# A graph kernel: comparing degrees between tiles on ScalarE in the first averaging layer

## The diff under test

The long comparisons with earlier tiles leave VectorE (L473) and become Sign passes of ScalarE, like those with later tiles. Both kinds move into layer 0, one after the second and one after the fourth eviction of each tile. Positions are computed at the start of layer 1, the scatter of the records follows there on GpSimd, they are read back at the 17th tile of that layer, and `settle_order`, unchanged, runs after its 19th step. The row of degrees and the signs lie in the memory of `O` and `ATT`.

```diff
@@ rank stage, ScalarE
-                        for t in range(NTILE - 1):
-                            if t >= 2:
-                                act.wait_ge(compared, t - 1)
-                            act.activation(signs[:, t % 2, (t + 1) * P:], drow[:, (t + 1) * P:], ACT.Sign, bias=below[:, t:t + 1],
-                                           accum_out=part[:, 1, t:t + 1]).then_inc(compared, 1)
@@ rank stage, VectorE
                         for t in range(NTILE):
                             mine = drow[:, t * P:(t + 1) * P]
                             deg = cnt[:, t:t + 1]
-                            if t:
-                                s.go(dve.tensor_scalar(junk[:, 0:t * P], drow[:, 0:t * P], deg, 0.0, ALU.is_ge, ALU.add,
-                                                       accum_out=part[:, 0, t:t + 1]))
...
-                        dve.wait_ge(compared, NTILE - 1)
-                        s.link(dve.tensor_tensor(part[:, 1, :], part[:, 1, :], later[:], ALU.add))
-                        s.link(dve.tensor_scalar(part[:, 1, :], part[:, 1, :], 0.5, None, ALU.mult))
-                        s.link(dve.tensor_reduce(posf[:], part[:].rearrange("p a t -> p t a"), AX.X, ALU.add))
-                        s.go(dve.tensor_copy(pos[:], posf[:]))
@@ new functions
+        def compare_tile(act, t, side, compared, n):
+            here = slice(0, t * P) if side == 0 else slice((t + 1) * P, NP)
+            if n >= 2:
+                act.wait_ge(compared, n - 1)
+            act.activation(signs[:, n % 2, here], drow[:, here], ACT.Sign, bias=(up_to, below)[side][:, t:t + 1],
+                           accum_out=part[:, side, t:t + 1]).then_inc(compared, 1)
+        def order_nodes(s, dve):
+            s.link(dve.tensor_tensor(part[:, 0:2, :], part[:, 0:2, :], others[:], ALU.add))
+            s.link(dve.tensor_scalar(part[:, 0:2, :], part[:, 0:2, :], 0.5, None, ALU.mult))
+            s.link(dve.tensor_reduce(posf[:], part[:].rearrange("p a t -> p t a"), AX.X, ALU.add))
+            s.link(dve.tensor_copy(pos[:], posf[:]))
@@ averaging layers, ScalarE, layer 0, after the two copies of eviction m
+                                    if m == 1 and t:
+                                        compare_tile(act, t, 0, compared, next(comparisons))
+                                    if m == 3 and t + 1 < NTILE:
+                                        compare_tile(act, t, 1, compared, next(comparisons))
@@ averaging layers, SyncE
-                                if t == NTILE // 2:
-                                    sp.wait_ge(placed, 16 * NTILE)
-                                    sp.dma_start(node[:], node_tab.rearrange("(t p) c -> p t c", p=P)).then_inc(read_back, 16)
-                            sp.wait_ge(read_back, 16)
...
+                                if layer == 1 and i == 16:
+                                    sp.wait_ge(placed, 16 * NTILE)
+                                    sp.dma_start(node[:], node_tab.rearrange("(t p) c -> p t c", p=P)).then_inc(read_back, 16)
+                            if layer == 1:
+                                sp.wait_ge(read_back, 16)
@@ averaging layers, VectorE
                         if layer == 1:
+                            order_nodes(s, dve)
+                            dve.sem_inc(ordered, 1)
                             dve.memset(A2, 0.0).then_inc(zeroed, 1)
-                            settle_order(s, dve)
...
                             step(s, dve, order[i], layer, sum_ps[:, i % 2, :], freed, updated)
+                            if layer == 1 and i == 18:
+                                dve.wait_ge(read_back, 16)
+                                settle_order(s, dve)
@@ averaging layers, GpSimd
-                        if layer == 0:
+                        if layer == 1:
+                            pool.wait_ge(ordered, 1)
                             place_nodes(pool)
```

More of the change, by code:

```diff
@@ L1 @@
+import itertools
 import math
@@ L195, in build_program @@
         reach = sb("reach", [NBLK, NWINB], F32, l0)
+        drow = O[:].rearrange("p t d -> p (t d)")
+        signs = ATT[:].rearrange("p t d -> p (t d)").bitcast(BF16).rearrange("p (a n) -> p a n", a=2)
+        below = sb("below", [P, NTILE], F32, l0)
+        up_to = sb("up_to", [P, NTILE], F32, l0)
+        others = sb("others", [P, 2, NTILE], F32, l0)
+        part = sb("part", [P, 4, NTILE], F32, l0)
+        posf = sb("posf", [P, NTILE], F32, l0)
         pos = sb("pos", [P, NTILE], I32, l0)
@@ L394, in build_program @@
                 diag = sb("diag", [P, NTILE, P], F32, c1)
[L395 to L399, removed]
                 tots = sb("tots", [P, NTILE], F32, c1)
@@ L403, in build_program @@
                 firstf = sb("firstf", [P, NTILE], F32, c1)
-                part = sb("part", [P, 4, NTILE], F32, c1)
-                posf = sb("posf", [P, NTILE], F32, c1)
                 first_i = sb("first_i", [P, NTILE], I32, c1)
@@ L411, in build_program @@
                 pre_ps = psum("pre_ps", [P, 512], c1)
-                (diag_made, row_made, row_kept, prefixed, below_made, compared, own, firsts, first_out, windows_in) = (
-                    sem(n, c1) for n in ("diag_made", "row_made", "row_kept", "prefixed", "below_made", "compared",
-                                         "own", "firsts", "first_out", "windows_in"))
+                diag_made, row_made, row_kept, prefixed, own, firsts, first_out, windows_in = (
+                    sem(n, c1) for n in ("diag_made", "row_made", "row_kept", "prefixed", "own", "firsts", "first_out",
+                                         "windows_in"))
                 with nc.Block() as block:
@@ L432, in _ @@
                             act.activation(drow[:, 512 * b:e], row_ps[:, 512 * b:e], ACT.Copy).then_inc(row_kept, 1)
-                        act.wait_ge(row_kept, -(-NP // 512))
-                        act.wait_ge(below_made, 1)
-                        for t in range(NTILE - 1):
-                            if t >= 2:
-                                act.wait_ge(compared, t - 1)
-                            act.activation(signs[:, t % 2, (t + 1) * P:], drow[:, (t + 1) * P:], ACT.Sign, bias=below[:, t:t + 1],
-                                           accum_out=part[:, 1, t:t + 1]).then_inc(compared, 1)
                     @block.vector
@@ L451, in _ @@
                         s.link(dve.memset(part[:], 0.0))
[L452 to L456, removed]
+                        s.go(dve.tensor_scalar(below[:], cnt[:], -1.0, -0.5, ALU.mult, ALU.add))
+                        s.go(dve.tensor_scalar(up_to[:], cnt[:], -1.0, 0.5, ALU.mult, ALU.add))
                         dve.wait_ge(prefixed, 1)
@@ L466, in _ @@
                         s.link(dve.tensor_scalar(real0[:], nodeid[:], float(N), None, ALU.is_lt))
+                        for t in range(NTILE):
+                            s.go(dve.memset(others[:, 0, t:t + 1], float(t * P)))
+                            s.go(dve.memset(others[:, 1, t:t + 1], float((NTILE - 1 - t) * P)))
+                        s.need(s.n)
                         dve.wait_ge(row_kept, -(-NP // 512))
@@ L880, in build_program @@
                 moved = [sem(f"moved{i}", c1) for i in range(TILES)]
-                read_back, weights_in, zeroed = (sem(n, c1) for n in ("read_back", "weights_in", "zeroed"))
+                read_back, weights_in, zeroed, compared, ordered = (
+                    sem(n, c1) for n in ("read_back", "weights_in", "zeroed", "compared", "ordered"))
                 if layer == 2:
@@ L925, in _ @@
                         if layer == 0:
+                            comparisons = itertools.count()
                             for t in range(NTILE):
```

## What the kernel has to compute

```python
deg = maximum(segment_sum(ones, edge_dst), 1)      # 3125 nodes, 53125 edges
res = tmp = h
for i in range(3):
    tmp = tmp + segment_sum(tmp[edge_src], edge_dst) / deg[:, None]
    res = res + tmp / (1.0 + i)
x = layernorm(x + res)
# then: a Moebius sum in edge order, an attention layer, a two-layer MLP
```

## Where the time went without the edit

| | |
|---|---|
| median of three runs | 2634.71 us (2632.91 to 2637.52) |
| the profiled execution's own time | 2632.28 us |
| its span in the trace | 2630.5 us |
| VectorE busy | 1722.9 us (65%) |
| GpSimd busy | 1306.0 us (50%) |
| TensorE busy | 868.8 us (33%) |
| ScalarE busy | 596.5 us (23%) |

### Its profile

One profiled execution on the slowest core, in us unless ns is written; L12 is line 12 of the kernel. 1 busy time (PEld: TensorE's weight loads), 2 busy tenths in 40 slices (PEclk: granted clock), 3 DMA queues, 4 the chain that ended last, 5 costly groups with the idle time before them and its releaser, 6 DMA issues. The chain is left out here.

```text
span 2630.5 us, 25900 instructions
## 1 busy us (share of the span) xinstructions
PE 868.8 (33%) x4761; PEld 519.1 (20%) x4761; DVE 1722.9 (65%) x5884; ACT 596.5 (23%) x2043; POOL 1306.0 (50%) x1361
## 2 busy tenths in 40 slices
PE   1207887798920010111111320600012322232235
PEld 0103333465510010111111320300001211111114
DVE  7888889654631465656568788635566665666565
ACT  1332323100000344434345421111111111111002
POOL 2004111155025777777777510367577576776703
PEclk9857888899965555555555675855556666666667
DMA  1001121254522333333445630334445456554720
GB/s 41 0 9 64 63 77 63 80 201 141 188 49 48 86 82 81 88 89 89 89 86 93 117 92 0 125 106 117 102 124 165 136 149 127 179 162 131 137 68 25
DMA packets 212912, 254.56 MB, mean 97 GB/s; under 512 B 86865, under 2 KB 172184, under 8 KB 212748
## 3 DMA queue, kind: packets, MB, share of 16 engines
q0 software_dynamic: 45808, 85.38, 16.6%
q1 hardware_dynamic: 141372, 128.19, 16.1%
q10 hardware_dynamic: 25568, 39.33, 4.0%
HBM read 180.81 MB, written 72.01 MB: 96 GB/s over the span
## 5 line engine op out<-in xcount | busy, mean ns | idle before, releaser
L1429 POOL DMA_INDIRECT rank_rows<-m_tab,half_slots x492 | 533.4, 1084 | 234.8 <-issue 172.8
L1274 POOL DMA_INDIRECT pair<-t_tab,slot x492 | 508.6, 1034 | 236.0 <-issue 144.8
L747 PE MATMUL sum_ps<-split,adj 128*128 128x384 bf16 x1875 | 344.2, 349 | 24.4 <-issue 12.3
L1296 PE MATMUL acc<-wrow,ident 128*128 128x512 f32 x192 | 143.1, 837 | 621.8 <-DVEq L2275 621.8
L1443 PE MATMUL acc<-attr_rows,hot 128*32 128x128 f32 x1000 | 129.1, 369 | 633.4 <-ACT hot L1452 630.9
L1511 DVE TENSOR_TENSOR dot_prod<-rank_rows,X 128x640 f32<-128x640 f32 (+1 forms) x108 | 76.5, 762 | 261.7 <-DMA rank_rows<-m_tab,half_slots 230.5
L1443 PEld LDWEIGHTS acc<-attr_rows,hot 128*32 128x32 f32 x1000 | 106.8, 150 | 655.6 <-ACT hot L1452 637.2
L1465 ACT ACTIVATE dot_prod<-dot_prod 128x128 f32<-128x128 f32 x492 | 144.3, 294 | 382.5 <-DVE dot_prod L1511 382.5
L747 PEld LDWEIGHTS sum_ps<-split,adj 128*128 128x128 bf16 x1875 | 195.9, 105 | 169.8 <-issue 62.6
L1004 DVE TENSOR_SCALAR key_hot<-iota_k,edge_col 128x275 bf16<-128x275 f16 x600 | 181.9, 304 | 0.0
L1474 ACT ACTIVATE O<-O,ab 128x128 f32<-128x128 f32 x492 | 147.5, 387 | 117.8 <-DVEq L1594 117.8
(11 more groups left out here) (377 smaller groups left out, 2190.1 us busy)
## 6 DMA issues: line engine op xcount, KB each, us to landing
adj<-adj_tab SPq DMA_DIRECT2D x42, 800.0 KB, 4.3
attr_rows<-in_edge_attr_dram SPq DMA_DIRECT2D x100, 320.0 KB, 4.1
kept_rows<-keep ACTq DMA_DIRECT2D x50, 640.0 KB
kept<-kept_rows SPq DMA_DIRECT2D x48, 640.0 KB, 4.2
adj_tab<-adj SPq DMA_DIRECT2D x25, 800.0 KB, 3.5
rank_rows<-m_tab,half_slots POOLq DMA_INDIRECT x492, 2.8
pair<-t_tab,slot POOLq DMA_INDIRECT x492
kept_scores<-small ACTq DMA_DIRECT2D x50, 40.0 KB
```

The costliest lines, as they stand in the source:

```text
L747: mm = pe.matmul(out, lhs[:, h, :], split[:, h].rearrange("p a d -> p (a d)"), start=h == 0, stop=h == NTILE - 1)
L1274: pool.indirect_dma_start(rows[q][:, k, :], None, table, bass.IndirectOffsetOnAxis(ap=slot[q][:, k:k + 1], axis=0)).then_inc(rows_in[q], 16)
L1296: pe.matmul(acc[:, 0:4 * P].rearrange("p (k d) -> p k d", k=4), ident[:], rows[:, 0:4, 0:D], start=start, stop=False, skip_group_check=True)
L1429: pool.indirect_dma_start(rows[q][:, k, :], None, m_tab, bass.IndirectOffsetOnAxis(ap=slot[q // 2][:, k // G, at_k:at_k + 1], axis=0)).the ...
```

## A guess before measuring

The prediction took VectorE to set the pace before the first averaging layer, with ScalarE's half off the path. Its sum was 2634.7 - 44.5 + 2 = about 2592 us, range 2584 to 2602 us.

## Timing with the edit

Run time went down by 1.7%.

The kernel after takes 2590.38 us (median of four runs, 2588.68 to 2594.36), where the kernel before takes 2635.59 us (2632.91 to 2637.52). The ratio is 0.9831, 95% interval 0.9814 to 0.9848. The profiled execution took 2588.68 us, with a span of 2586.8 us, 43.7 us less than the 2630.5 us of before.

What follows compares the result with a forecast made beforehand.

Steps and rivals of the forecast that it cites:

- main term: Rank stage before layer 0: removing VectorE's 24 long comparisons saves about 43.5 us, the four small position operations about 1 us.
- a loss of up to 2 us: Layer 0: the Sign pass after the second eviction delays the third by at most about 2 us; at most 2 us lost.
- The way to slower: Layer 0: if products waited last for evictions behind Sign passes, 89 us added, near 2680 us; chance of slower 0.03.
- A pass costs what the prediction took: Layer 0, ScalarE: 2.85 us for 3072 columns, about 3.7 us per tile for two Sign passes with overheads.
- GpSimd in layer 1: Second layer: scatters put first split some 45 us late; idling 1.80 us per tile, GpSimd catches up near layer's end; 0 to 4 us.
- The step that failed: Second layer: moving the chain of small settings from its start, where it held the first update, to its middle is about even.
- the +2 us that the sum allowed for layers 0 and 1: Allowance of 2 us added in the sum, beside expected losses of at most 2 us in layer 0 and 0 to 4 in layer 1.

## Afterwards

### Why the prediction was right, and where its steps missed

The main cause: the 24 long comparisons with earlier tiles, 45.1 us of VectorE, stood on the path of the rank stage, and in layer 0 ScalarE does the same work in time that it spent waiting. The stage that ranks the nodes shrank from 60.81 us to 16.74 us, and the kernel from 2635.59 to 2590.38 us. With the long comparisons put back on VectorE, their result unused, and everything else of the change kept, the kernel took 2638.59 us. With all Sign passes (ScalarE's comparisons) in the rank stage instead of layer 0 it took 2646.14 us, as VectorE then stood 56.81 us at the stage's end until they were done.

The two traces, cut at the same events, account for the whole 43.7 us of span:

| from, to | before, us | after, us | difference |
|---|---|---|---|
| start, first comparison inside a tile | 115.36 | 116.14 | +0.78 |
| first comparison, records | 60.81 | 16.74 | -44.07 |
| records, first one-hot of layer 0 | 26.28 | 23.95 | -2.33 |
| first one-hot, last step of layer 0 | 303.79 | 303.62 | -0.17 |
| last step, TensorE's start in layer 1 | 5.24 | 3.20 | -2.04 |
| that start, last split of layer 1 | 108.10 | 110.23 | +2.13 |
| last split, TensorE's start in layer 2 | 1.62 | 3.71 | +2.09 |
| that start, end | 2009.30 | 2009.21 | -0.09 |

"Settings" below are the small values for the later layers that VectorE computes in one chain from the sorted nodes. Point by point:

- The prediction was 2592 us, in a range of 2584 to 2602 us; 2590.38 us came. Its main term, 43.5 us for the long comparisons and 1 us for the position arithmetic that leave VectorE's rank stage, measured 44.07 us there.
- The prediction gave layer 0 a loss of up to 2 us, because ScalarE's Sign passes stand in front of evictions (the copies of TensorE's blocks out of PSUM). The delay is real, but no loss shows: 300.61 us with the passes, 300.69 us before, 300.93 us with the passes taken out of the layer. The buffer that a late third eviction holds is asked for only behind the sums of another tile, as the prediction said, and TensorE waited for an eviction once, 0.3 us. The way to slower that the prediction named, all 89 us of passes on the path and about 2680 us in all, did not come: the passes are 87.9 us of work, but none of it is what TensorE waits for.
- A pass costs what the prediction took, 2.85 us at 3072 columns. The Trainium skill's page "ScalarE: Activation LUTs" gives, under "What ACT_TABLE_LOAD costs", about 280 ns plus 0.833 ns per column for an activation with a bias from memory. For 3072 columns that makes an estimate of 2.84 us by that page, and the trace agrees: 2.85 us.
- GpSimd in layer 1 was mis-sized. The prediction added 24.4 us of busy and 20.8 us of idle time to a scatter of 45 us, and had GpSimd's splits, which come behind it, catch up just about at the layer's end, for 0 to 4 us of loss. But 13.46 us of that idle time lay ahead of the first scatter, in the stage before it. The scatters took 33.1 us after the change, and the splits had caught up 42 us before the layer's end. TensorE waited for none of them. The first scatter in the kernel before:

```profile
200.26 1.01 POOL L525 DMA_INDIRECT node_tab<-rec,pos  x1 [13.46 <-issue]
```

- The step that failed: the prediction called the move of the chain of settings, from the start of layer 1 to its middle, about even, because it would stop holding the first update. That gain was not there: in the kernel before, the chain did hold VectorE's first update, but TensorE did not need it yet and ran the layer's 625 products in one piece of 104.40 us. In the middle of the layer the chain delays the next update, and TensorE waits 2.65 us. In the profiled execution of the kernel after, the granted clock stayed at 1.00 behind this wait, and layer 1 took 2.13 us more than before. Three other kernels have the chain in the same place and the same wait: the change with the long comparisons put back on VectorE, the change with all Sign passes in the rank stage, and the kernel before with the scatter, its read-back and the settings moved alone. In them the granted clock fell to 0.50 there, and layer 1 took 111.68 to 112.86 us, 3.6 to 4.8 us more than before.
- The pauses between stages were not in the sum. The stretches that hold them changed by -2.33, -2.04 and +2.09 us. The last two cancel: GpSimd's drain of about 2.1 us at the end of a layer moved with the scatter from layer 0 to layer 1 (see the last section). So the +2 us that the sum allowed for layers 0 and 1 did come, as +2.13 us, but from the chain of settings that the prediction had called even, and the shorter pause ahead of layer 0 made up for it. That the total lies within 2 us of the forecast is in part luck.
- Moving the scatter, the read-back and the settings alone, with all comparisons left in the rank stage, gave 2637.41 us, ratio 1.001 (0.9997 to 1.0022). This part of the change only follows the comparisons; it brings no time.

### What to carry to other kernels

Ask of each engine in each stage what ends the others' waits: work that stands on the path of one stage can cost nothing in another where its engine waits for its inputs, even if it nearly doubles that engine's busy time there, as here with ScalarE, 90 us before and 165 us after. See that it lies behind what the next wait needs, and that the buffer it delays is asked for late. An idle time summed over a group of instructions includes what lay before the first of them; take the timeline for the length of a burst. When a chain of small operations moves, ask at both places whether anyone waits for what it delays.

### What the runs showed of the hardware

The pauses between stages, which the profile puts down to "issue", are not fixed. From layer 0 to layer 1 TensorE's pause was 7.02 us with the scatter in layer 0, and 4.93 to 4.98 us in the four kernels with it in layer 1; from layer 1 to layer 2 it was 5.32 us and 7.38 to 7.42 us. The trace shows what moves: the drain that GpSimd runs at the end of the layer, before all engines go on. It took 2.10 us at the end of a layer with the 25 scatters and 0.05 us at the end of one without. The rows give its duration in ns (min, median, max) and its start; first the kernel before at the end of layer 0 and of layer 1, then the kernel after.

```profile
L889 POOLq DRAIN  x1: 2098/2098/2098, 508.0 to 508.0; - x1
L889 POOLq DRAIN  x1: 46/46/46, 619.8 to 619.8; - x1
...
L889 POOLq DRAIN  x1: 46/46/46, 462.2 to 462.2; - x1
L889 POOLq DRAIN  x1: 2102/2102/2102, 574.1 to 574.1; - x1
```

In all five kernels and at both places TensorE's first product of the next layer starts 1.38 to 1.44 us behind the end of this drain. In the kernel before, GpSimd was through with its last scatter at 232 us, 276 us ahead of the long drain. Why the drain is long even so stays open.

Ahead of layer 0 VectorE's pause was 4.36, 4.35 and 4.34 us in the three kernels with the long comparisons in its rank stage, with the scatter in layer 0 in one of them and in layer 1 in two. It was 2.08 us in the two kernels without them. In the long pauses two packets on the queues that the profile marks "instruction", of 8 and 16 KB, start 1.0 to 1.5 us behind VectorE's last branch, and VectorE starts 2.85 to 2.88 us behind that branch; in the short ones no such packet starts before VectorE does, 0.58 us behind the branch. That fits a wait for program code, but no run tried it.

A short wait of TensorE can cost more than its length. After the same 2.65 us of waiting in layer 1 the granted clock was at 1.00, the upper level of 2.4 GHz, in the kernel after. In the three other kernels with the chain of settings in that place it stood at 0.50, the lower level of 1.2 GHz, for 3.41 us that began during the wait or within 0.3 us of its end. Over the six us from the end of the wait it was 1.00 against 0.72 to 0.77 in the mean, and TensorE began 37 products there in the kernel after against 27 in the one with the long comparisons put back on VectorE. Why the clock stayed up in the one and not in the others is not known.

GpSimd's splits run faster when they come out of step with VectorE. The timeline of GpSimd in layer 1 of the kernel after, with a backlog and without one:

```profile
506.13 0.43 POOL L766 TENSOR_TENSOR rest_t<-X,split 128x128 f32<-128x128 f32 x1
...
507.85 0.57 POOL L766 TENSOR_TENSOR rest_t<-X,split 128x128 f32<-128x128 f32 x1
508.49 0.77 POOL L767 CAST split<-rest_t 128x128 bf16<-128x128 f32 x1
...
532.74 0.92 POOL L766 TENSOR_TENSOR rest_t<-X,split 128x128 f32<-128x128 f32 x1
```

The first of the two subtractions of a split (L766) takes 0.43 us alone and 0.92 us where it starts beside VectorE's comparison of `iota_w` with `attr_col` (0.82 us, from 532.54 us on). Over the 25 tiles of layer 1 its sum fell from 22.5 us to 16.0 us. The first copy fell from 10.0 to 8.4 us, the second rose from 7.7 to 10.6 us (0.77 us at 508.49 us, where VectorE's comparison runs from 508.17 us on), and the second subtraction stayed at 10.7 us. All four fell from 50.9 us to 45.7 us. The Trainium skill's page "SBUF — State Buffer" says, under "SBUF: two separate sides", that a VectorE operation with two SBUF inputs and a GpSimd operation that reads SBUF exclude each other from a shared pair of ports for a whole instruction. The trace agrees, with 0.92 us against 0.43 us.
